# One transformer layer on one core: the feed-forward output added to the residual by a DMA instead of by VectorE

**Profile.** How to read it: one execution, slowest core, us unless ns; L and a number is a source line. 1 busy time by engine, 2 the same in 40 slices (tenths; PEclk the granted TensorE clock), 3 DMA queues, 4 the chain that set the end, 5 groups by cost and what they waited for, 6 DMA issues and landing times.

```text
span 317.5 us, 9534 instructions
## 1 busy us (share of the span) xinstructions
PE 274.8 (87%) x3910; PEld 209.1 (66%) x3910; DVE 254.8 (80%) x504; ACT 213.1 (67%) x364; POOL 119.2 (38%) x133
## 2 busy tenths in 40 slices
PE   8979497883986899989998999899989999586796
PEld 8967386773455685778577857785778578334555
DVE  2876297979399978999899989998998798839473
ACT  5442529985594829894989498949894988345080
POOL 2868054895523526262626262222221111111100
PEclk9997699999699799999999999999999999889999
DMA  7559454999652867959785976657555513322602
GB/s 250 113 134 329 103 114 69 143 161 199 129 85 53 149 86 172 133 95 142 172 131 95 143 160 96 118 72 166 68 102 75 133 36 70 92 42 35 125 7 68
DMA packets 53258, 37.03 MB, mean 117 GB/s; under 512 B 33632, under 2 KB 46176, under 8 KB 52960
## 3 DMA queue, kind: packets, MB, share of 16 engines
q1 hardware_dynamic: 43136, 22.97, 34.4%
q0 software_dynamic: 9216, 12.59, 27.5%
q10 hardware_dynamic: 864, 0.88, 0.8%
HBM read 16.23 MB, written 4.19 MB: 64 GB/s over the span
## 4 chain that ended last, share of the span: by engine, by line
PE 29%; DVE 24%; issue 10%; ACT 7%; DMA 1%; SPq 0%; ACTq 0%; DVEq 0%
PE ps L932 29%; DVE row_max L456 4%; DVE w L563 3%; ACT act L828 2%; DVE prob_t L466 2%; DVE w L567 2%; DVE shifted L460 2%; ACT L828 2%; DVE n L444 1%; DVE stats L430 1%; DVE hid L424 1%; ACT k_x L799 1%; DVE n_parts L450 1%; DVE n L405 1%; DVE n_parts L418 1%
## 5 line engine op out<-in xcount | busy, mean ns | idle before, releaser
L932 PE MATMUL ps<-n_t,t 128*128 128x512 f16 x256 | 62.2, 394 | 12.4 <-DMA n_t<-n_parts 7.8
L932 PE MATMUL ps<-t,w 128*128 128x256 bf16 x512 | 61.2, 277 | 2.7 <-DVE w L567 2.7
L799 ACT ACTIVATE k_x<-ps,cols_sb,k_down 128x256 f32<-128x256 f32 x124 | 59.8, 569 | 2.3 <-PE ps L932 2.3
L303 POOL DMA_INDIRECT hid<-in_table,idx_sb x32 | 52.6, 1644 | 13.9 <-issue 8.5
L932 PEld LDWEIGHTS ps<-t,w 128*128 128x128 f16 x512 | 50.3, 99 | 10.7 <-DVE w L567 3.2
L932 PEld LDWEIGHTS ps<-n_t,t 128*128 128x128 bf16 x256 | 24.8, 101 | 41.6 <-DMA n_t<-n_parts 8.4
L828 ACT ACTIVATE act<-ps,cols_sb 128x512 f32<-128x512 f32 x64 | 41.2, 701 | 12.3 <-PE ps L932 11.9
L567 DVE TENSOR_TENSOR w<-act,w 128x512 f16<-128x512 f32 x64 | 42.7, 682 | 2.6 <-ACT w L836 1.5
L932 PE MATMUL ps<-n_t,w_hi 128*128 128x256 f16 x256 | 38.5, 273 | 1.7 <-DVE hid L424 1.4
L335 POOL DMA_DIRECT2D hid<-in_rows x16 | 16.3, 1022 | 57.6 <-DVE n L444 57.6
L319 POOL TENSOR_SCALAR var<-mom 128x2 f32<-128x2 f32 x16 | 5.8, 362 | 84.8 <-DVE mom L436 84.8
(11 more groups left out here) (86 smaller groups left out, 483.3 us busy)
## 6 DMA issues: line engine op xcount, KB each, us to landing
v_x<-v_sb SPq DMA_DIRECT2D x64, 68.0 KB, 3.3
hid<-in_rows SPq DMA_DIRECT2D x16, 256.0 KB, 4.6
hid<-bo_all POOLq DMA_DIRECT2D x16, 256.0 KB, 5.8
hid<-in_rows POOLq DMA_DIRECT2D x16, 256.0 KB, 4.5
out<-y SPq DMA_DIRECT2D x14, 256.0 KB, 2.3
w<-in_w SPq DMA_DIRECT2D x2, 1024.0 KB, 7.4
n_t<-n_parts SPq DMA_TRANSPOSE x56, 3.3
hid<-in_table,idx_sb POOLq DMA_INDIRECT x32, 5.1
```

The costliest lines, as they stand in the source:

```text
L303: nc.gpsimd.indirect_dma_start(hid[:, tile(c, t)], None, table, bass.IndirectOffsetOnAxis(ap=idx_sb[:, c * T + t:c * T + t + 1], axis=0), ...
L799: last = nc.scalar.activation(k_x[:, c % 2, g, h, :], ps[:, BANK_K, g * CT:(g + 1) * CT], ACT.Identity, bias=cols_sb[:, col:col + 1], scal ...
L932: return nc.tensor.matmul(o, l, r, start=start, stop=stop)
```

**Starting point.**

| what | value |
|---|---|
| median of 3 runs | 318.19 us (317.12 to 318.95) |
| the profiled execution | 319.27 us, its span 317.5 us |
| busy in the span | PE 274.8 us (87%), DVE 254.8 (80%), ACT 213.1 (67%), POOL 119.2 (38%) |
| stretch 177:193 (an odd step) | PE busy 15.23 of 16 us, DVE 14.39, ACT 12.91, POOL 7.36, clock 1.00, DMA share 0.86 |
| stretch 193:209 (the even step behind it) | PE busy 14.96 of 16 us, DVE 15.41, ACT 12.32, POOL 4.23, clock 1.00, DMA share 0.53 |
| stretch 273:289 (step 15) | PE busy 11.86 of 16 us, DVE 10.89, ACT 8.30, POOL 0.94, clock 0.89, DMA share 0.29 |
| `hid<-bo_all`, an adding DMA from SBUF to SBUF issued by POOL, 16 of 256 KB | 5.8 us from issue to landing, 1453 ns of POOL each |

**Computes.**

```python
h = take(W, x) + b                                   # x: 16 x 256 tokens, width 256
h = h + attention(layernorm(h))                      # 16 heads of 16; softmax(q k^T / 4) v, then an output projection
u = gelu(layernorm(h) @ ternary(W1).T + b1)          # 256 -> 1024
out = h + u @ ternary(W2).T + b2                     # 1024 -> 256: the addition that the diff moves
```

**Change tried.** For blocks 0 to 5 (12 chunks), ACT copies the down products of a chunk from PSUM to `y`, at the head of the odd step and ahead of `queries`. POOL then issues a DMA that adds `y` to the chunk's rows in `hid`, ahead of its gathers, and SP's queue stores `hid` to the output once that DMA has landed. The store stands where it stood in SP's order. DVE's two `finish` calls leave the loop and `normalise2` takes their place, ahead of `turn_probs` where it was behind it. Blocks 6 and 7 are finished by DVE as before.

```diff
--- before.py
+++ after.py
@@ -139,6 +139,7 @@
         b2_added = [sem(f"b2_added{i}") for i in range(4)]
         n1_landed = [sem(f"n1_landed{i}") for i in range(3)]
         vx_landed = [sem(f"vx_landed{i}") for i in range(2)]
+        y_added = [sem(f"y_added{i}") for i in range(2)]
         y_stored = [sem(f"y_stored{i}") for i in range(2)]
         n2_landed = sem("n2_landed")
         (ones_ready, v_cleared, v_ones_ready, expo_ready, masks_ready) = (
@@ -269,8 +270,14 @@
             out_v = out.rearrange("(c t p) e -> c p t e", t=T, p=P)
 
             def store(m, p):
-                sp.wait_ge(y_ready, 2 * m + p + 1)
-                sp.dma_start(out_v[2 * m + p], y[:, p]).then_inc(y_stored[p], 16)
+                c = 2 * m + p
+                if m < LAST - 1:
+                    sp.wait_ge(y_added[p], 16 * (m + 1))
+                    sp.dma_start(out_v[c], hid[:, chunk(c)].rearrange("p (t e) -> p t e", t=T))\
+                        .then_inc(y_stored[p], 16)
+                    return
+                sp.wait_ge(y_ready, c + 1)
+                sp.dma_start(out_v[c], y[:, p]).then_inc(y_stored[p], 16)
 
             for s in range(-1, NC):
                 if down_block(s - 1) is not None:
@@ -334,6 +341,14 @@
                 pool.wait_ge(n2_ready, c + 1)
                 nc.gpsimd.dma_start(hid[:, chunk(c)], rows[:, ROW_B2, :], accum_op=ALU.add)\
                     .then_inc(b2_added[c % 4], 16)
+
+            def add_down(m, p):
+
+                c = 2 * m + p
+                pool.wait_ge(y_ready, c + 1)
+                pool.wait_ge(b2_added[c % 4], 16 * (c // 4 + 1))
+                nc.gpsimd.dma_start(hid[:, chunk(c)], y[:, p].rearrange("p t e -> p (t e)"), accum_op=ALU.add)\
+                    .then_inc(y_added[p], 16)
 
             nc.gpsimd.memset(expo[:], -0.5).then_inc(expo_ready, 1)
             pool.wait_ge(idx_landed, 16)
@@ -370,6 +385,9 @@
                     deviation2(s - 1)
                 else:
                     add_down_bias(s - 1)
+                if down_block(s - 1) is not None:
+                    add_down(down_block(s - 1), 0)
+                    add_down(down_block(s - 1), 1)
                 if live(s + 6):
                     gather(s + 6)
                 if s == 3:
@@ -571,8 +589,7 @@
                 c = 2 * m + p
                 dve.wait_ge(down_done, c + 1)
                 dve.wait_ge(b2_added[c % 4], 16 * (c // 4 + 1))
-                if m >= 1:
-                    dve.wait_ge(y_stored[p], 16 * m)
+                dve.wait_ge(y_added[p], 16 * m)
                 nc.vector.tensor_tensor(y[:, p], ps[:, BANK_UP + T * p:BANK_UP + T * p + T, 0:E],
                                         hid[:, chunk(c)].rearrange("p (t e) -> p t e", t=T), ALU.add).then_inc(y_ready, 1)
 
@@ -682,8 +699,7 @@
                     if live(s + 3):
                         normalise1(s + 3)
                 else:
-                    finish(down_block(s - 1), 0)
-                    finish(down_block(s - 1), 1)
+                    normalise2(s - 1)
                 turn_probs(s)
                 if s == 3:
                     statistics2(s - 1)
@@ -692,7 +708,6 @@
                     parts(n, 4)
                     parts(n, 5)
                 else:
-                    normalise2(s - 1)
                     if live(s + 3):
                         normalise1(s + 3)
                 scale_context(s)
@@ -835,6 +850,13 @@
                     act_e.wait_ge(down_done, 2 * m)
                 nc.scalar.activation(act_hi[:, f, :], act[:, f, :], ACT.Copy).then_inc(hi_copied, 1)
 
+            def down_copied(m, p):
+                act_e.wait_ge(down_done, 2 * m + p + 1)
+                if m >= 1:
+                    act_e.wait_ge(y_added[p], 16 * m)
+                nc.scalar.activation(y[:, p], ps[:, BANK_UP + T * p:BANK_UP + T * p + T, 0:E], ACT.Copy)\
+                    .then_inc(y_ready, 1)
+
             def magnitudes(w):
                 act_e.wait_ge(wff_landed[w], 16)
                 nc.scalar.activation(sizes[:, w, :], w12[:, w, :], ACT.Abs, accum_out=abs_sum[:, w:w + 1])\
@@ -895,6 +917,9 @@
                     if live(s + 3):
                         high_part1(s + 3)
                 else:
+                    if down_block(s - 1) is not None:
+                        down_copied(down_block(s - 1), 0)
+                        down_copied(down_block(s - 1), 1)
                     if live(s + 1):
                         queries(s + 1)
                     exponentials(s)
```

**Forecast.** The prediction took ScalarE's order to set the odd steps and TensorE's wait for the additions to hold step 15. It summed 318.2 - 3.2 + 0.2 = 315.2 us, 8 times in 10 between 313.6 and 319.2.

**After the run.** The edit saved 1.3% of the run time.

The change takes the median from 318.83 to 314.49 us (6 runs each, 313.4 to 315.4 after; the first three of the 6 before gave the 318.19 further up): ratio 0.9867, 95% interval 0.9838 to 0.9897, which is 3.3 to 5.2 us. The profiled execution after took 313.4 us, its span 311.6.

The account below looks back on a forecast made before the run.

Parts of the forecast that it names:

- The odd steps: Ordinary odd steps: VectorE's two additions, 1.28 us, hide beside ScalarE's exponentials, so the step's 16 us stay.
- the spared time: Ordinary odd step: what VectorE saves ends in its wait for ScalarE, 0.87 us before the low part of the context.
- ScalarE's copies: Before the queries: two copies take about 1.3 us, in idle time of about 2.6 us each, 25.9 us over 10 times.
- The size in step 15: Step 15: TensorE's 3.3 us wait for the additions goes, moving the chain behind the contexts by about 3 us.
- no further gain: Step 15's up products: clock 0.89 in that stretch, 3.63 us for 16 elsewhere; nothing more taken for it.
- The adding DMAs: Six steps: stores wait for them, so values' placing and transposes start some 4 us later; 0.2 us off the gain.
- The other side: Six steps: late transposes hold ScalarE's next high part about 1.2 us each, ending at 322 us; slower by over 0.5%: 0.15.
- The sum: Whole kernel: 318.2 - 3.2 + 0.2 = 315.2 us.

**Why the prediction came out right, and which of its terms were off.**

**The main cause.** The gain comes from one place. In step 15, the last step of the loop, no projections for a next chunk stand between the scores and the up products, so TensorE waited 3.28 us until VectorE had added the down products and so read the PSUM banks. With the copies on ScalarE the banks are read beside the scores, and the up products start 2.92 us earlier. From step 15's row maxima to the contexts (the products of the probabilities with the values) it is 8.46 us before and 5.00 after, so 3.46 less; to the last addition of the kernel it is 42.43 us before and 38.81 after. With the change made only for the one block that is finished in step 15 the stretch to the last addition took 38.80, and the run 314.70 us; with the change made for the five other blocks alone the run took 317.99, against 318.25 for the kernel before.

**The odd steps.** The prediction said that in an ordinary odd step the additions hide, since VectorE's transposition of the probabilities needs ScalarE's exponentials anyway and ScalarE's order sets the step. Right: the ten steps 5 to 14, five of them with the change, last 157.21 us before and 157.19 after, and in the odd steps up to 11 the chain of waits runs through ScalarE in both kernels. In step 13 it ran through the additions before, but the exponentials ended so close to them that the transposition starts 3.60 us behind the row maxima either way. It named the wrong place for the spared time, though. It put it into VectorE's wait ahead of the low part of the context, which was 0.87 us and is 0.85 after. Of the 1.28 us, 1.15 went into two new gaps further ahead: 0.48 us before the transposition and 0.67 us before the reciprocals.

**ScalarE's copies.** The prediction took about 1.3 us for two, in idle time ahead of the queries. They take 0.60 us each, and the idle time there fell from 25.9 to 12.3 us in ten places, while 6.6 us of idle time now stand ahead of the copies. In the odd step looked at they delay nothing: the exponentials start 2.52 us behind the row maxima before and after.

**The size in step 15.** The prediction took about 3 us for the wait and "no further gain" for the clock. Here it was off in two terms that nearly cancel, so the size came out near partly by luck. The clock was a loss of its own: behind the wait of 3.28 us the granted clock fell from 1.00 to 0.50, from 2.4 to 1.2 GHz, for about 3 us, and the 16 up products took 5.30 us instead of 3.63. With constant products in the wait and the additions where they were, the clock stayed at 1.00 and the contexts came 6.77 us behind the row maxima instead of 8.46, so the clock alone is 1.69 of the 3.46 us. The Trainium skill, page "TensorE: Matmul & The Clock Gate", section "Wait — 56ns, not 53.3ns?", gives 426.7 ns from start to start for products of 512 columns at 1.2 GHz and 215.7 ns at 2.4 GHz. By these, sixteen take 6.8 and 3.5 us, an estimate from that page; the trace agrees at 2.4 GHz, where eight such products took 1.90 us and four 1.04, so 0.215 us each, and sixteen 3.63; the 5.30 us, with the clock low for part of them, lie between the two estimates. Against this the earlier start is worth only 1.77 us, and not the whole wait, since the contexts behind the up products now stand 1.06 us in a wait for the transposed probabilities.

**The adding DMAs.** The prediction said that the transfers behind the stores would start some 4 us later, and took 0.2 us off. The first part holds: the values' placing starts 4.9 us later in an odd step, the transposes 4.3. But no engine waited for them in the ordinary steps, and the five blocks whose adding DMAs fall there left the ten steps at 157.20 us and the run no longer (317.99 against 318.25 us). In step 15 TensorE waits 0.36 us for transposed rows, and 0.35 in a kernel that has none of these DMAs. So no cost shows in the traces where the prediction took 0.2; the times alone, with about 1.2 us of room either way, can't tell the two apart. The adding DMA takes 5.8 us to land, POOL 1.43 us to issue. The Trainium skill, page "DMA: Bandwidth & Descriptors", section "Rules for kernel authors", has casts and accumulations issued from GpSimd, and says to issue a DMA early and wait for it late; as to the first, no run here issued one from another engine; as to the second, the trace agrees in that the landing lay beside the engines' work: the one waiting was SP's queue, 7.6 us in the odd step looked at, and no engine.

**The other side.** The prediction's way to a slower kernel was late transposes that hold ScalarE's next high part in six steps. That mechanism didn't set in: the steps kept their length, 157.19 us for ten.

**The sum.** 315.2 us predicted, 314.49 measured. The median fell from 318.83 by 4.3 us (3.3 to 5.2). The traces show 3.46 of it in step 15 and 0.16 in the landing of the last transposes, which took 2.77 to 3.03 us over the six kernels profiled, though they have the same code there. Nothing in the steps carries the remaining 0.7, and 3.5 is within the interval; the kernels that only took away the wait of step 15 were 3.6 and 3.7 us under the kernel before.

**What the change itself needed.** Moving the two additions of that one block ahead of the row maxima on VectorE gave 314.54 us and the same 38.80 us from the row maxima to the last addition. What counts is when the banks are read, not which engine reads them; the DMA and ScalarE's copies are one way to do it.

**What to carry to other kernels.**

Work spared on VectorE, which is busy 80% of the span, was worth nothing in ten steps (157.21 and 157.19 us), since VectorE then waited for ScalarE and TensorE instead. In the one step where TensorE waited for that work, having its result sooner was worth 3.5 us, whether or not VectorE was spared it. So look for the step that differs, here the last one, where the work that hid a wait has run out, and try first to move the same instruction earlier on its engine. When a wait of TensorE goes away, look at the granted clock behind it as well, and at the next wait that then ends last.

**What the runs showed of the hardware.**

After 3.28 us without a product, TensorE in the kernel before first ran at clock 1.00 for about half a microsecond, from 275.67 us, and then at 0.50 until about 279.6 us (worked out from the means of 0.58 from 276 to 277 and 0.71 from 279 to 280). What the low clock cost, some 1.7 us (5.30 against 3.63), so lies wholly in the stretch that looks busy. When the fall comes is not fixed: with the same wait in the kernel that changes the five other blocks alone, the mean clock was already 0.91 from 273 to 274 us, where the products began at 273.95, and 0.50 from 274 to 277; there the sixteen took 5.21 us. With constant products in the wait the clock stayed at 1.00. Two copies of 512 columns from PSUM by ScalarE took 1.2 us together, VectorE's two additions of the same shape 1.28.
